# Attention and mixture-of-experts kernel: gate and table work in eleven parts, gate buffers cleared a step sooner, first and tail turns moved

## The chip, the cores and the metric

The kernel runs on one core of a Trainium2 chip. The metric is the device time of one execution in microseconds; the time before is the median of three runs, the profile is one more execution. Five engines work beside each other, each with its own instruction queue: TensorE (PE, and PEld for its weight loads), VectorE (DVE), ScalarE (ACT), GpSimd (POOL) and SyncE (SP), which here only issues DMAs. They wait for one another with semaphores written out by hand.

## The reference

Two layers over 2048 tokens of width 128 (8 sequences of 256), 16 heads of width 8. The second layer's feed-forward is a mixture of 8 experts, of which each token takes the two best:

```python
x = x + _L0_attn_ref(_layernorm(x, axis=-1), ...)        # q, k, v, softmax(q k) v, Wout, and its own residual
x = x + _L0_ffn_ref(_layernorm(x, axis=-1), ...)
# _L0_ffn_ref:  q, k with bias and rotary; attention; Wo
x1 = _layernorm(x + attn_out, g1, be1)
gate_probs = softmax(x1 @ Wg + bg)
topk_p, topk_i = top_k(gate_probs, 2);  topk_p = topk_p / sum(topk_p)
h = gelu(x1 @ W1[e] + b1[e]);  y = h @ W2[e] + b2[e]      # only the two chosen experts e count
return _layernorm(x1 + sum_e comb[e] * y[e], g2, be2)
```

All matmuls are float32 or split into a high and a low float32r part.

## The kernel before

**Attention.** There are 16 tasks: 8 sequences in each of two layers. A pipeline of steps `s` works on several tasks at once: `front` (norm, q, k, v), `load`, `mid` (row maxima of the scores, `mid_scores` on TensorE and `mid_max`, line 1183, on VectorE), `main` (`main_scores`, line 599, and the exp on ScalarE, line 825) and `tail` (`values`, line 621, z, output projection, norm, gate logits). Within a step a loop over 16 heads `h` interleaves these. `TASKS` is 16, so the last full step is `s = 15`: its main task is 15 and its tail task 14. The tail of task 15 has no step of its own and is worked off among the first blocks.

**The gate.** When tokens' logits are there, VectorE picks the two experts: `gate_scores`, `gate_first`, `gate_rest`, `gate_second`, `gate_sums`, `gate_shares`, `gate_index` and `gate_alt`, in four parts (tiles 0 to 7, 8 to 11, 12 and 13, 14 and 15; a tile is 128 tokens). In part 0 the sums are done by GpSimd (`gate_sums` there); `gate_clear` on GpSimd sets its buffers, and the first `gate_scores` waits for it (`gate_set`). TensorE counts how many earlier tokens chose an expert (`count_spots`), ScalarE makes the second share's exp (`gate_exps`; its function table is swapped in and out once blocks have begun, as these use Gelu). GpSimd then writes each token's row into a list sorted by expert in DRAM, one indirect DMA for 128 rows (`send_rows`, line 1348; 32 in all).

**The tables.** `table_counts`, `table_rows`, `table_used` on VectorE work out, for each of four phases, which expert each block of 128 rows belongs to and where it begins. Phase n gives blocks up to 9, 17, 21 and 39 once the rows of its tiles are sent. SP waits for both before it fetches the first row block of a phase (`get_rows`, line 393); it has 8 buffers, so block k also waits until block k - 8 is done.

**The blocks.** 39 blocks run as a software pipeline, `block_step(k)` on each engine. TensorE: `load_expert(k + 1)`, `up(k)` (lines 460 to 465: bias and three split matmuls), `turn_x(k + 2)` (line 447, transpose of the fetched rows), `turn_h(k - 1)` (line 477), `down(k - 2)` (lines 491 to 496). ScalarE: Gelu (line 756), copy of the turned x (747), copy of the turned h (765), scaled copy of y (774). VectorE: the low parts of x (`rest_x`, 1091, and a cast, 1092) and h (1101), then y (1110). GpSimd writes each block's output rows back with an indirect DMA (`send_y`, line 1357; four buffers).

**Where the two meet.** Before, `load_expert(0)`, `turn_x(0)` and `turn_x(1)` sit in heads 14 and 15 of the last step; the tail work of tasks 14 and 15, gate parts 2 and 3 and tables 1 to 3 sit between whole block steps, in an order written out by hand for each engine. On GpSimd the normalisation `rstd_last(15)` and the four row writes of part 2 sit ahead of output 2, those of part 3 ahead of output 8:

```python
for k in range(NBLK):
    if k == 2:
        rstd_last(tail)
        send_rows(0, 12, 14)
        send_rows(1, 12, 14)
    if k == 8:
        send_rows(0, 14, 16)
        send_rows(1, 14, 16)
    send_y(k)
```

Of the kernel before, what the change touches and what calls it, by code (L numbers as in the profile page):

```python
# [41 lines left out]
P = 128  # L42
# [47 lines left out]
def build(nc, x_in, wq_a, wk_a, wv_a, wout_a, wq_b, bq, wk_b, bk, wv_b, bv, wo_b, bo, wg, bg, w1, b1, w2, b2,  # L90
# [9 lines left out]
    with ExitStack() as ctx:  # L100
# [174 lines left out]
        totals = sb("totals", [P, EXPERTS])  # L275
# [23 lines left out]
        with nc.Block() as block:  # L299
# [110 lines left out]
            def _(pe):  # L410
# [100 lines left out]
                def block_step(k):  # L511

                    load_expert(k + 1)
                    up(k)
                    turn_x(k + 2)
                    turn_h(k - 1)
                    down(k - 2)

                for s, front, load, mid, main, tail in steps():
# [152 lines left out]
                    for h in range(HEADS):  # L672
# [26 lines left out]
                        if s == TASKS - 1:  # L699
                            if h == 9: count_spots(1)  # L700
                            if h == 14:
                                load_expert(0)
                                turn_x(0)
                            if h == 15: turn_x(1)
# [6 lines left out]

                block_step(0)
                values(tail, 3)
                tail_x1(TASKS - 2)
                block_step(1)
                tail_logits(TASKS - 2)
                tail_zt()
                block_step(2)
                tail_z2()
                block_step(3)  # L720
                tail_out()
                block_step(4)
                count_spots(2)
                block_step(5)
                pe.wait_ge(index_ready, 3)
                tail_x1(tail)
                block_step(6)
                tail_logits(tail)
                block_step(7)
# [9 lines left out]
            def _(act):  # L739
# [64 lines left out]
                for s, front, load, mid, main, tail in steps():  # L804
# [69 lines left out]
                    for h in range(HEADS):  # L874
# [19 lines left out]
                        if s == TASKS - 1:  # L894
                            if h == 7: gate_exps(1)
                            if h == 14: take_x(0)
                            if h == 15: take_x(1)
# [12 lines left out]

                unit_last(TASKS - 2)
                block_step(0)
                take_values(tail, 1)
                tail_x1(TASKS - 2)
                block_step(1)
                block_step(2)
                tail_z2()
                block_step(3)
                gate_exps(2)
                block_step(4)  # L920
                unit_last(tail)
                block_step(5)
                tail_x1(tail)
                block_step(6)
                block_step(7)
                gate_exps(3)
                for k in range(8, NBLK + 2):
                    block_step(k)
# [4 lines left out]
            def _(dve):  # L933
# [95 lines left out]
                def gate_index(part):  # L1029
# [4 lines left out]
                    if COUNT_TO[part] > tiles.stop:  # L1034
                        nc.vector.tensor_copy(totals[:], spot[part][:, tiles.stop])
# [11 lines left out]
                def table_counts(part):  # L1047
# [4 lines left out]
                    link(nc.vector.tensor_tensor(above, totals[:].unsqueeze(2).broadcast_to([P, EXPERTS, NT]),  # L1052
# [97 lines left out]
                for s, front, load, mid, main, tail in steps():  # L1150
# [76 lines left out]
                    for h in range(HEADS):  # L1227
# [25 lines left out]
                        if s == TASKS - 1:  # L1253
# [19 lines left out]
                            if h == 14: rest_x(0)  # L1273
                            if h == 15: rest_x(1)

                block_step(0)
# [6 lines left out]
                gate_scores(2)  # L1283
                gate_first(2)
                gate_rest(2)
                table_rows(1)
                block_step(3)
                tail_res()
                gate_second(2)
                gate_sums(2)  # L1290
                gate_shares(2)
                block_step(4)
                gate_index(2)
                gate_alt(2, 12, 14)
                block_step(5)
                x1_rows(tail)
                table_used(1)
                block_step(6)
# [16 lines left out]
                block_step(11)  # L1315
                table_counts(3)
                block_step(12)
                table_rows(3)
                for q in range(QUARTERS):
                    block_step(13 + q)  # L1320
                    last_base(q)
                for k in range(13 + QUARTERS, NBLK + 2):
                    block_step(k)
# [7 lines left out]
            def _(pool):  # L1331
# [28 lines left out]
                def gate_clear():  # L1360

                    for e in range(EXPERTS):
                        nc.gpsimd.memset(rank[:, e:e + 1], float(EXPERTS - e))
                    nc.gpsimd.memset(used[:], 0.0)
                    nc.gpsimd.memset(used_rows[:], 0.0)
                    nc.gpsimd.memset(d_used[:], float(REGION))
                    pool.wait_ge(parts_out[(TASKS - 1) % 2], 16 * (TASKS // 2))
                    nc.gpsimd.memset(by_two[:, 0:2], 0.0)
                    nc.gpsimd.memset(by_four[:, 0:4], 0.0)
                    nc.gpsimd.memset(earlier[:, 0], 0.0)  # L1370
                    nc.gpsimd.memset(in_qkp[:, 256:264 + (NT + 1) * EXPERTS], 0.0).then_inc(gate_set, 1)

                def gate_sums():
# [3 lines left out]
                    pool.wait_ge(gate_set, 1)  # L1377
# [34 lines left out]
                for s, front, load, mid, main, tail in steps():  # L1412
# [98 lines left out]
                    if s == TASKS - 3:  # L1511
                        gate_clear()
# [126 lines left out]
```

## Time and profile before

| | |
|---|---|
| median of 3 runs | 473.38 us (470.7 to 475.68) |
| the profiled execution's own time | 471.42 us |
| its span in the trace | 469.6 us |
| busy, share of the span | PE 85%, DVE 66%, ACT 65%, POOL 57% |
| Indirect row writes (line 1348) and block outputs (line 1357) | 32 and 39 |

Times in rows are microseconds from the span's start. In a row of a timeline stand start, duration, engine, line, operation, output <- input with shapes, the count xN of merged instructions and, in brackets, how long the engine sat idle ahead of it and whose work ended that. PEclk is the granted TensorE clock as a share of full speed.

### The profile page before, as it was taken

How to read it: one execution, taken by the hardware profiler on the slowest of the kernel's cores; microseconds unless marked ns; L12 is line 12 of the kernel's file. 1: busy time of each engine (PE TensorE's matmuls, PEld its weight loads, DVE VectorE, ACT ScalarE, POOL GpSimd, SP SyncE). 2: the span in 40 equal slices, each digit the busy share in tenths (PEclk: the TensorE clock that was granted, in tenths of full speed). 3: DMA queues.
4: the chain of work that ended last, by engine and by line, in shares of the span. 5: the costliest groups of instructions: out<-in, count | busy, mean ns of one | idle time of the engine just before them, and what ended most of it. 6: DMA issues, size and time to landing. Idle time of an engine off the chain costs nothing.

```text
span 469.6 us, 10479 instructions
## 1 busy us (share of the span) xinstructions
PE 397.2 (85%) x3147; PEld 286.8 (61%) x3147; DVE 310.4 (66%) x805; ACT 307.1 (65%) x686; POOL 267.8 (57%) x443
## 2 busy tenths in 40 slices
PE   2488998999999999999999798587878699999550
PEld 1256666667666666766766555354767599999420
DVE  2567776677777877877876877543759565555254
ACT  4546877778888787877877577453747266666322
POOL 8746644646588867579658276643254433433443
PEclk9999999999999999999999999968899899999966
DMA  4388856876454531232331200120011112111143
GB/s 117 102 235 217 247 198 128 259 247 179 101 173 119 165 108 63 58 98 55 75 102 58 70 32 19 47 63 28 25 47 54 51 47 59 42 41 41 28 163 89
DMA packets 40811, 47.54 MB, mean 101 GB/s; under 512 B 5924, under 2 KB 33955, under 8 KB 40755
## 3 DMA queue, kind: packets, MB, share of 16 engines
q1 hardware_dynamic: 38452, 42.64, 32.0%
q0 software_dynamic: 2304, 4.24, 2.8%
q8 instruction: 27, 0.44, 0.4%
q14 instruction: 28, 0.22, 0.2%
HBM read 24.10 MB, written 23.22 MB: 101 GB/s over the span
## 4 chain that ended last, share of the span: by engine, by line
PE 54%; POOL 15%; DVE 9%; issue 6%; DMA 5%; another core or an unknown queue 4%; SPq 4%; ACT 3%; POOLq 0%; ACTq 0%; DVEq 0%
PE bank L599 10%; PE bank L621 9%; PE bank L563 9%; DVE negmax L1183 4%; PE bank L491 3%; PE bank L477 3%; PE bank L463 3%; PE bank L496 3%; PE bank L541 3%; PE bank L460 2%; PE bank L581 2%; PE bank L465 2%; PE bank L637 1%; POOL parts L1457 1%
## 5 line engine op out<-in xcount | busy, mean ns | idle before, releaser
L1183 DVE TENSOR_REDUCE negmax<-bank 128x2 f32<-128x512 f32 x256 | 169.6, 685 | 65.0 <-PE bank L563 64.2
L825 ACT ACTIVATE probs<-bank 128x512 f32<-128x512 f32 x256 | 145.2, 596 | 40.1 <-PE bank L599 34.9
L599 PE MATMUL bank<-qstack,kstack 128*128 128x256 f32 x512 | 122.3, 323 | 1.7 <-DVE negmax L1183 0.8
L563 PE MATMUL bank<-kstack,qstack 96*128 96x512 f32 x256 | 104.9, 415 | 9.7 <-DVE negmax L1183 6.3
L599 PEld LDWEIGHTS bank<-qstack,kstack 128*128 128x128 f32 x512 | 83.3, 193 | 38.4 <-ACT probs L825 18.8
L1357 POOL DMA_INDIRECT expert_out<-probs,qk x39 | 38.4, 984 | 69.3 <-DVE probs L1110 67.6
L621 PE MATMUL bank<-probs,vones 128*18 128x256 f32 x1024 | 70.3, 394 | 0.7 <-issue 0.7
L563 PEld LDWEIGHTS bank<-kstack,qstack 96*128 96x128 f32 x256 | 48.9, 192 | 15.7 <-DVE negmax L1183 7.4
L621 PEld LDWEIGHTS bank<-probs,vones 128*18 128x18 f32 x1024 | 24.1, 99 | 30.2 <-issue 16.0
L810 ACT ACTIVATE qstack<-bank 32x128 fp32r<-32x128 f32 x128 | 34.3, 268 | 7.6 <-PE bank L581 5.7
L756 ACT ACTIVATE vones<-bank 128x512 f32<-128x512 f32 x39 | 23.4, 599 | 22.0 <-PE bank L465 21.9
L1091 DVE TENSOR_TENSOR kstack<-bank,kstack 128x128 fp32r<-128x128 f32 x39 | 11.4, 291 | 35.7 <-ACT kstack L747 32.8
L1101 DVE TENSOR_TENSOR kstack<-bank,kstack 128x512 fp32r<-128x512 f32 x39 | 26.9, 689 | 10.8 <-issue 3.8
L491 PE MATMUL bank<-w2s,kstack 128*128 x156 | 28.9, 309 | 2.6 <-issue 2.6
L818 ACT ACTIVATE zT<-bank 128x256 f32<-128x256 f32 x32 | 12.3, 384 | 24.5 <-PE bank L621 20.4
L765 ACT ACTIVATE kstack<-bank 128x512 fp32r<-128x512 f32 x39 | 23.5, 603 | 5.3 <-remote 4.1
L496 PE MATMUL bank<-w2s,kstack 128*128 x156 | 24.4, 280 | 0.0
L477 PE MATMUL bank<-ident,vones 128*128 128x128 f32 x156 | 24.4, 280 | 0.0
L1477 POOL TENSOR_SCALAR mt<-negmax 128x16 fp32r<-128x16 f32 x32 | 7.1, 221 | 30.0 <-DVE negmax L1183 29.2
L491 PEld LDWEIGHTS bank<-w2s,kstack 128*128 128x128 f32 x156 | 21.8, 196 | 2.9 <-issue 2.9
L1446 POOL TENSOR_TENSOR qk<-qk,rope 128x512 f32<-128x512 f32 x8 | 10.3, 1284 | 22.1 <-DVE qkp L1174 22.1
L774 ACT ACTIVATE probs<-bank,qstack 128x128 f32<-128x128 f32 x30 | 11.1, 370 | 15.5 <-PE bank L496 8.6
(211 smaller groups left out, 747.0 us busy)
## 6 DMA issues: line engine op xcount, KB each, us to landing
slots<-rows SPq DMA_DIRECT2D x17, 520.0 KB, 5.1
qk_parts<-parts SPq DMA_DIRECT2D x16, 512.0 KB, 2.7
qstack<-qk_parts SPq DMA_DIRECT2D x48, 128.0 KB
kstack<-qk_parts SPq DMA_DIRECT2D x192, 32.0 KB
w_raw<-L_ffn_W SPq DMA_DIRECT2D x16, 256.0 KB, 5.5
w1h<-expert_out SPq DMA_DIRECT2D x4, 512.0 KB, 5.2
qstack<-slots SPq DMA_DIRECT2D x30, 65.0 KB, 1.8
out<-probs SPq DMA_DIRECT2D x4, 256.0 KB, 2.3
```

Source lines behind the costliest of these rows:

```text
L477: mm = nc.tensor.transpose(ht_bank[k % 2][:, c * P:c * P + P], hs[k % NX][:, c * P:c * P + P], ident[:])
L491: nc.tensor.matmul(y_bank[k % 2][:, 0:2 * D], hh[k % NX][:, c * P:c * P + P], w2s[:, e, c].rearrange("p a d -> p (a d)"), start=(c == 0), ...
L496: mm = nc.tensor.matmul(y_bank[k % 2][:, 0:D], hl[k % NX][:, c * P:c * P + P], w2s[:, e, c, 0, :], start=False, stop=(c == FC - 1))
L563: nc.tensor.matmul(row_bank(mid, h)[:], q[0:BIAS_ROW, h // GH, i * P:i * P + P], k[0:BIAS_ROW, two:two + 2, :], start=True, stop=True).the ...
L599: mm = nc.tensor.matmul(st_bank[n % 3][:, i * SEQ:i * SEQ + SEQ], kstack[main % 3][:, head, i * P:i * P + P], qstack[main % 3][:, head // ...
L621: mm = nc.tensor.matmul(pv_bank[QUAD * j:QUAD * j + 2 * VCOLS, half * SEQ:half * SEQ + SEQ], vones[t % NV][:, i, GH * half + j, odd * VCOL ...
L765: nc.scalar.activation(hh[k % NX], ht_bank[k % 2][:], ACT.Copy).then_inc(hh_done, 1)
L810: last = nc.scalar.activation(qstack[t % 3][BIAS_ROW:P, 2 * half + g, i * P:i * P + P], front_bank[at:at + SLOT, 0:P], ACT.Copy)
L825: nc.scalar.activation(probs[:, n % NP].rearrange("p i t -> p (i t)"), st_bank[n % 3][:], ACT.Exp, scale=SCALE).then_inc(exp_done, 1)
L1101: nc.vector.tensor_tensor(hl[k % NX], ht_bank[k % 2][:], hh[k % NX].bitcast(F32), ALU.subtract).then_inc(hl_done, 1)
L1183: nc.vector.tensor_reduce(negmax[mid % 2][:, two:two + 2, i], row_bank(mid, h)[:].rearrange("p (j t) -> p j t", j=2), AX.X, ALU.max, negat ...
L1357: pool.indirect_dma_start(y_dram, bass.IndirectOffsetOnAxis(ap=give[:, k:k + 1], axis=0), ys[k % NY], None, bounds_check=TOP * TOKENS - 1, ...
```

## The change

- TensorE: `load_expert(0)`, `turn_x(0)`, `turn_x(1)` leave heads 14 and 15 and stand behind the last score; the last `values`, `tail_x1(14)` stand ahead of block 0. `block_step` takes a function `between` that it calls behind `up(k)`: the tail's `tail_zt`, `tail_z2`, `tail_out` and the last `tail_logits` go inside blocks 2, 3, 4 and 7. `count_spots(2)` and `tail_x1(15)` come a block later.
- ScalarE and VectorE: the same order. On VectorE gate parts 2 and 3 and tables 1 to 3 are cut into smaller groups, one behind each of blocks 2 to 15; `table_rows(2)` comes behind block 12 (was 9), `table_rows(3)` behind 15 (was 12), `x1_rows(15)` behind 10 (was 5). `totals` gets one slot per part.
- GpSimd: `gate_clear` moves to the step before, ahead of `front_vbias`; three of its memsets, which need other buffers free, move into `gate_sums`. The last `rstd_last` and the row writes of parts 2 and 3 come one or two outputs later.

```diff
-        totals = sb("totals", [P, EXPERTS])
+        totals = sb("totals", [P, len(PHASES), EXPERTS])
...
-                def block_step(k):
+                def block_step(k, between=None):
                     load_expert(k + 1)
                     up(k)
+                    if between:
+                        between()
                     turn_x(k + 2)
...
-                            if h == 14:
-                                load_expert(0)
-                                turn_x(0)
-                            if h == 15: turn_x(1)
...
+                load_expert(0)
+                turn_x(0)
+                values(tail, 3)
+                turn_x(1)
+                tail_x1(TASKS - 2)
                 block_step(0)
-                values(tail, 3)
-                tail_x1(TASKS - 2)
                 block_step(1)
                 tail_logits(TASKS - 2)
-                tail_zt()
-                block_step(2)
-                tail_z2()
-                block_step(3)
-                tail_out()
-                block_step(4)
+                block_step(2, tail_zt)
+                block_step(3, tail_z2)
+                block_step(4, tail_out)
+                block_step(5)
                 count_spots(2)
-                block_step(5)
+                block_step(6)
                 pe.wait_ge(index_ready, 3)
                 tail_x1(tail)
-                block_step(6)
-                tail_logits(tail)
-                block_step(7)
+                block_step(7, lambda: tail_logits(tail))
                 block_step(8)
                 block_step(9)
                 count_spots(3)
...
+                take_x(0)
                 unit_last(TASKS - 2)
+                take_values(tail, 1)
+                take_x(1)
+                tail_x1(TASKS - 2)
                 block_step(0)
-                take_values(tail, 1)
-                tail_x1(TASKS - 2)
                 block_step(1)
                 block_step(2)
+                block_step(3)
                 tail_z2()
-                block_step(3)
+                block_step(4)
                 gate_exps(2)
-                block_step(4)
+                block_step(5)
                 unit_last(tail)
-                block_step(5)
+                block_step(6)
                 tail_x1(tail)
-                block_step(6)
                 block_step(7)
+                block_step(8)
                 gate_exps(3)
...
+                rest_x(0)
+                rest_x(1)
                 block_step(0)
                 x1_rows(TASKS - 2)
                 block_step(1)
...
                 tail_z()
                 block_step(2)
                 gate_scores(2)
+                table_rows(1)
+                block_step(3)
                 gate_first(2)
                 gate_rest(2)
-                table_rows(1)
-                block_step(3)
                 tail_res()
+                block_step(4)
                 gate_second(2)
                 gate_sums(2)
+                block_step(5)
                 gate_shares(2)
-                block_step(4)
                 gate_index(2)
+                block_step(6)
                 gate_alt(2, 12, 14)
-                block_step(5)
-                x1_rows(tail)
                 table_used(1)
-                block_step(6)
+                block_step(7)
                 tail_logits(tail)
                 gate_scores(3)
                 gate_first(3)
                 gate_rest(3)
-                block_step(7)
+                block_step(8)
                 gate_second(3)
                 gate_sums(3)
+                block_step(9)
                 gate_shares(3)
-                block_step(8)
-                gate_alt(3, 14, 16)
-                table_counts(2)
-                block_step(9)
-                table_rows(2)
                 gate_index(3)
                 block_step(10)
+                x1_rows(tail)
+                gate_alt(3, 14, 16)
+                block_step(11)
+                table_counts(2)
+                block_step(12)
+                table_rows(2)
+                block_step(13)
                 table_used(2)
-                block_step(11)
+                block_step(14)
                 table_counts(3)
-                block_step(12)
+                block_step(15)
                 table_rows(3)
...
+                    nc.gpsimd.memset(in_qkp[:, 256:264 + (NT + 1) * EXPERTS], 0.0).then_inc(gate_set, 1)
+                def gate_sums():
+                    tiles = GATE_TILES[0]
+                    n = tiles.stop
                     pool.wait_ge(parts_out[(TASKS - 1) % 2], 16 * (TASKS // 2))
                     nc.gpsimd.memset(by_two[:, 0:2], 0.0)
                     nc.gpsimd.memset(by_four[:, 0:4], 0.0)
...
                     if s == TASKS - 3:
-                        gate_clear()
                         gate_sums()
...
+                        if front == TASKS - 1:
+                            gate_clear()
                         front_vbias()
...
                 for k in range(NBLK):
-                    if k == 2:
+                    if k == 3:
                         rstd_last(tail)
+                    if k == 4:
                         send_rows(0, 12, 14)
                         send_rows(1, 12, 14)
-                    if k == 8:
+                    if k == 9:
                         send_rows(0, 14, 16)
```

## Rows read from the trace of the kernel before

**Rows 1.** TensorE's line 460, the first matmul of `up`, from 377 to 437 us

```profile
L460 PE MATMUL bank<-kstack,qstack x24: 442/445/455, 377.7 to 435.2; 128*128 x24
```

**Rows 2.** Busy time by stretch: columns are stretch, length, engines, PEclk, DMA share, GB/s

```profile
316.00:376.00 60.00, 45.55 (x281) 37.66 (x282) 37.08 (x168) 31.79 (x70) 24.80 (x28) 0.91 0.14 41
376.00:437.00 61.00, 61.00 (x441) 55.54 (x440) 34.21 (x98) 39.41 (x97) 23.64 (x25) 1.00 0.16 45
```

**Rows 3.** Waits of TensorE, 314.7 to 376 us: total us, times, longest us

```profile
PE bank L447 <- DVE kstack L1091: 6.0, 3, 4.6
PE bank L491 <- issue: 2.6, 1, 2.6
PE bank L666 <- ACT x1t L869: 1.9, 1, 1.9
...
PE bank L426 <- DVE v_raw L990: 1.4, 1, 1.4
```

**Rows 4.** Timeline of ScalarE, instructions that waited for TensorE or for an unnamed source

```profile
284.43 0.60 ACT L825 ACTIVATE probs<-bank 128x512 f32<-128x512 f32 x1 [1.04 <-PE bank L599]
...
323.67 0.39 ACT L818 ACTIVATE zT<-bank 128x256 f32<-128x256 f32 x1 [4.12 <-remote]
...
348.68 0.60 ACT L765 ACTIVATE kstack<-bank 128x512 fp32r<-128x512 f32 x1 [4.12 <-remote]
...
369.48 0.37 ACT L774 ACTIVATE probs<-bank,qstack 128x128 f32<-128x128 f32 x1 [6.03 <-remote]
```

**Rows 5.** Timeline of GpSimd: last writes of three trains of indirect DMAs

```profile
321.00 0.96 POOL L1348 DMA_INDIRECT slots<-parts,index  x1 [0.30 <-issue]
...
346.57 1.00 POOL L1357 DMA_INDIRECT expert_out<-probs,qk  x1 [0.31 <-issue]
...
365.81 0.96 POOL L1348 DMA_INDIRECT slots<-probs,index  x1 [0.30 <-issue]
```

**Rows 6.** Timeline of VectorE in the step of task 13

```profile
258.89 0.22 DVE L961 TENSOR_REDUCE best<-logits 128x8 f32<-128x64 f32 x1 [2.77 <-POOL qkp L1371]
```

**Rows 7.** Timeline of TensorE in the step of task 13

```profile
260.15 0.51 PE L563 MATMUL bank<-kstack,qstack 96*128 96x512 f32 x1 [1.84 <-DVE negmax L1183]
```

**Rows 8.** Timeline of GpSimd, first memsets of `gate_clear`

```profile
257.01 0.30 POOL L1363 MEMSET rank<- 128x1 f32 x8
```

**Rows 9.** Timeline of ScalarE at the transition: last exp, table load, first Gelu

```profile
315.62 0.60 ACT L825 ACTIVATE probs<-bank 128x512 f32<-128x512 f32 x1
...
317.50 1.28 ACT L756 ACT_TABLE_LOAD   x1
318.79 0.60 ACT L756 ACTIVATE vones<-bank 128x512 f32<-128x512 f32 x1
```

**Rows 10.** Timeline of VectorE: one block's work back to back, and what follows

```profile
352.52 0.29 DVE L1091 TENSOR_TENSOR kstack<-bank,kstack 128x128 fp32r<-128x128 f32 x1
...
353.65 0.17 DVE L981 TENSOR_TENSOR qkp<-qk,second 128x16 f32<-128x16 f32 x1
```

**Rows 11.** Timeline of VectorE: first and last instruction of a group between two blocks

```profile
336.07 0.41 DVE L1207 TENSOR_TENSOR res<-bank,r_b 128x256 f32<-128x256 f32 x1
...
338.89 0.16 DVE L1003 TENSOR_TENSOR tags<-share,rows 128x2 f32<-128x2 f32 x1
```

**Rows 12.** Timeline of TensorE: starts of block steps 3, 7, 8, 13 and 14

```profile
331.68 0.48 PE L460 MATMUL bank<-kstack,qstack 128*128 x1
...
345.15 0.48 PE L460 MATMUL bank<-kstack,qstack 128*128 x1
...
350.85 0.49 PE L460 MATMUL bank<-kstack,qstack 128*128 x1
...
366.38 0.45 PE L460 MATMUL bank<-kstack,qstack 128*128 x1
...
374.92 0.73 PE L460 MATMUL bank<-kstack,qstack 128*128 x1
```

**Rows 13.** Busy time and granted clock of one stretch, columns as in the second group

```profile
372.20:375.50 3.30, 3.30 (x16) 3.20 (x16) 2.87 (x11) 1.21 (x3) 0.98 (x1) 0.50 0.25 71
```

More of the change, by code:

```diff
@@ L895, in _ @@
                             if h == 7: gate_exps(1)
-                            if h == 14: take_x(0)
-                            if h == 15: take_x(1)
                     if s < -1:
@@ L909, in block_step @@
                     take_y(k - 2)
+                take_x(0)
                 unit_last(TASKS - 2)
+                take_values(tail, 1)
+                take_x(1)
+                tail_x1(TASKS - 2)
                 block_step(0)
-                take_values(tail, 1)
-                tail_x1(TASKS - 2)
                 block_step(1)
                 block_step(2)
+                block_step(3)
                 tail_z2()
-                block_step(3)
+                block_step(4)
                 gate_exps(2)
-                block_step(4)
+                block_step(5)
                 unit_last(tail)
-                block_step(5)
+                block_step(6)
                 tail_x1(tail)
-                block_step(6)
                 block_step(7)
+                block_step(8)
                 gate_exps(3)
-                for k in range(8, NBLK + 2):
+                for k in range(9, NBLK + 2):
                     block_step(k)
@@ L1034, in gate_index @@
                     if COUNT_TO[part] > tiles.stop:
-                        nc.vector.tensor_copy(totals[:], spot[part][:, tiles.stop])
+                        nc.vector.tensor_copy(totals[:, part], spot[part][:, tiles.stop])
                     link(nc.vector.tensor_tensor(cand[:, tiles], spot[part][:, tiles], route[:, CONST_BASE:CONST_BASE + EXPERTS].unsqueeze(1).broadcast_to(
@@ L1051, in table_counts @@
                     steps_at = CONST_STEP if part == len(PHASES) - 1 else CONST_FULL
-                    link(nc.vector.tensor_tensor(above, totals[:].unsqueeze(2).broadcast_to([P, EXPERTS, NT]),
+                    link(nc.vector.tensor_tensor(above, totals[:, part].unsqueeze(2).broadcast_to([P, EXPERTS, NT]),
                                                  route[:, steps_at:steps_at + NT].unsqueeze(1).broadcast_to([P, EXPERTS, NT]), ALU.is_ge))
@@ L1272, in _ @@
                             if h == 9: gate_index(1)
-                            if h == 14: rest_x(0)
-                            if h == 15: rest_x(1)
+                rest_x(0)
+                rest_x(1)
                 block_step(0)
@@ L1302, in _ @@
                 gate_rest(3)
-                block_step(7)
+                block_step(8)
                 gate_second(3)
                 gate_sums(3)
+                block_step(9)
                 gate_shares(3)
-                block_step(8)
-                gate_alt(3, 14, 16)
-                table_counts(2)
-                block_step(9)
-                table_rows(2)
                 gate_index(3)
                 block_step(10)
+                x1_rows(tail)
[5 more added lines that the diff above has]
+                block_step(13)
                 table_used(2)
-                block_step(11)
+                block_step(14)
                 table_counts(3)
-                block_step(12)
+                block_step(15)
                 table_rows(3)
                 for q in range(QUARTERS):
-                    block_step(13 + q)
+                    block_step(16 + q)
                     last_base(q)
-                for k in range(13 + QUARTERS, NBLK + 2):
+                for k in range(16 + QUARTERS, NBLK + 2):
                     block_step(k)
@@ L1366, in gate_clear @@
                     nc.gpsimd.memset(d_used[:], float(REGION))
[L1367 to L1370, printed above, removed]
                     nc.gpsimd.memset(in_qkp[:, 256:264 + (NT + 1) * EXPERTS], 0.0).then_inc(gate_set, 1)
@@ L1376, in gate_sums @@
                     n = tiles.stop
-                    pool.wait_ge(gate_set, 1)
+                    pool.wait_ge(parts_out[(TASKS - 1) % 2], 16 * (TASKS // 2))
+                    nc.gpsimd.memset(by_two[:, 0:2], 0.0)
+                    nc.gpsimd.memset(by_four[:, 0:4], 0.0)
+                    link(nc.gpsimd.memset(earlier[:, 0], 0.0))
                     pool.wait_ge(both_picked, TOP)
```

## The prediction

> **What bounds the kernel now.** I read the page first, then TensorE's block steps and waits, then the timelines of the stretch that the change touches. From 377 us on 24 block steps begin between 377.7 and 435.2 us [rows 1], one every 57.5 / 23 = 2.50 us, and TensorE is busy for all of 61 us; between 316 and 376 us it is busy for only 45.6 of 60 [rows 2]. So that stretch, where gate and table work is mixed into the first blocks, can still be shortened; behind it only TensorE's own work counts. Its longest waits there are 6.0 (three turns, one of them 4.6), 2.6, 1.9 and 1.4 us [rows 3].
>
> Who is late in them? In three places ScalarE waits 4.12, 4.12 and 6.03 us, until 323.67, 348.68 and 369.48 us, for something that the profile cannot name ("remote") [rows 4]. Its instructions wait for TensorE work that, by its own rows, was issued long before. Each wait falls into a train of row writes by GpSimd or ends within 3 us of its last write: the train of eight ends at 321.96 us; the second (four row writes, then block outputs) still runs at 346.57 us; the last row write of the third ends at 366.77 us [rows 5]. I read this as TensorE's semaphore updates being held while such a train runs. That is an inference. The change leaves the number and the size of these writes as they are.
>
> So of TensorE's 14.4 idle us some 9.1 go with the held updates (2.6, 1.9 and the 4.6), and some 5.3 with work ahead of the wanted instruction on VectorE or ScalarE. The change can remove the second kind; the first it can only move.
>
> **The change, part by part.**
>
> *Gate buffers a step sooner.* In the step of task 13 VectorE's first gate instruction waits 2.77 us for GpSimd's memsets [rows 6], and TensorE then 1.84 us for VectorE [rows 7]. With the memsets in the step before, that wait goes. VectorE is nearly full in this step, so TensorE gains between 1.84 and 2.77 us. GpSimd pays about 0.5 us earlier (0.30 us for eight of the memsets [rows 8], the others estimated at 0.2), ahead of its v-bias and of the step's second mask; the max rows on TensorE can start some 0.2 us late, less where VectorE has slack. I take 2.4, nearer the upper end, because the score that waited can then start right behind the matmul ahead of it. What follows, the row writes of this and the next two steps too, moves up with it.
>
> *First turns behind the last score.* Removed: a turn, a copy and a subtraction inside each of the last two heads. The last exp, at 315.62 us [rows 9], starts 0.27 us sooner, since no copy of block 0 sits ahead of it. The last `values` and `tail_x1` move ahead of block 0: TensorE waits about 1.0 us for that exp (over at about 315.9), then runs `values` (16 matmuls, estimated at 1.06 us at full clock and 1.9 at half), the second turn and the transposes, and `up(0)` begins at about 317.4 us. Behind it stands a new wait: the first Gelu needs its table, a load of 1.28 us [rows 9]. Before, it ran beside `up(0)`; now ScalarE first does the values copy, block 1's copy and x1t, so it loads from about 318.2 to 319.4 us, and `turn_x(3)` waits some 1.0 us for the copy behind the Gelu. Behind `tail_zt`, now inside block 2 and waiting for VectorE's logits, stand `turn_x(4)`, `turn_h(1)` and `down(0)`; ScalarE and VectorE wait for these. With nothing held, `up(3)` follows at about 324.4 us, against 331.68 [rows 12]: 7.3 us sooner. If updates are held until 323.65 us as now, VectorE's logits come at about 325.7, the z turn at 325.8, `down(0)` is over at 327.6, a half-clock stretch adds 0.6: `up(3)` at 328.2, 3.5 us sooner. I take 3.5, since the train that seems to hold them is unchanged; the bounds are -1 (the second rival) and 7.3.
>
> Of the table load a page speaks too: the Trainium skill (ScalarE: Activation LUTs, What ACT_TABLE_LOAD costs) gives about 2.66 us for each switch, load and drain together. The trace has the load at 1.28 us and the Gelu right behind it [rows 9], so it does not show that drain. By the page the switch would cost 1.4 us more here, and the sum below would be 463.6 instead of 462.2.
>
> *Eleven parts, and tail turns inside blocks.* A block costs VectorE 1.13 us back to back (352.52 to 353.65 [rows 10]), so 1.4 of every 2.50 us are free. Before, one lump between two blocks runs from 336.07 to 339.05 us, 3.0 us [rows 11]. In the new order no lump is above about 2.4 us, and most are 1.1 to 1.6. From `up(3)` at 331.68 to `up(14)` at 374.92 us there are 43.24 us for 11 steps [rows 12]: 27.5 at 2.50 each, about 2.0 for five groups of small tail matmuls (estimated at 0.4 each), and 13.7 lost. The second hold took 3.2 of these (step 7 is 5.70 us long), the third 6.0 (step 13, 8.54 us [rows 12]; half clock included, [rows 13]). The wait of `count_spots` for the sums took 1.4 [rows 3], with 0.3 around it; it goes, since the sums now stand a block ahead. The remaining 2.8 I put to steps behind VectorE's lumps; they go too. New here are the z turn (0.2) and small waits, since VectorE's lumps average 1.54 us against 1.4 free and ScalarE goes twice to the Exp table and back in these blocks: I put them at 1.0, between 0 and 2.5. So 3.2 + 6.0 + 1.2 = 10.4 of 13.7 stay: a gain of 3.3 us, between 1.8 and 4.5.
>
> *Costed at nothing.* `totals` with four slots makes the same copies. GpSimd's rsqrt, one block later, is ready about when ScalarE reaches the unit work behind block 5; without that cover it costs up to 0.9 us. Tables 2 and 3 come three blocks later: row 17's fetch waits for table 2 in SP's queue, and the fetches of rows 18 to 20 behind it. The table is ready about 4.6 us after `up(12)` starts; issue and landing take some 3.0; `turn_x(17)` comes 3 x 2.50 + 1.0 = 8.5 us after `up(12)`. That is a cover of 0.9 us; each us that VectorE is later beyond it costs one. The last row writes wait for `x1_rows`, now behind block 10, with block outputs 9 to 12 queued behind them on GpSimd; `take_y(13)`, which needs output 9's buffer, comes about 3 us after that lands.
>
> **The sum.** 2.4 + 3.5 + 3.3 = 9.2 us off the profiled execution's 471.4 (its span of 469.6 and 1.8 around it): 462.2. The median of the runs shown is 473.38, larger by a factor 1.004: 464.
>
> **Rivals.** *Holds shrink.* Behind an early train, at 284.43 us, ScalarE waits 1.04 us for TensorE [rows 4], so a hold has no fixed price. If the three vanished, 3.8 + 3.2 + 6.0 = 13 us more would go: 451; half of that: 458. Against it: every train behind 312 us has one.
>
> *The gain is swallowed at the transition.* If the first hold covers the last `values`, the copy waiting for it stands at the head of ScalarE's queue, with block 1's copy, x1t and the table load behind it. They then run one by one after 323.65 us, and `up(3)` comes at about 332.7, 1 us later than now instead of 3.5 sooner; with the 2.5 of small waits: 470. For it: the wait's end is set by the train, not by TensorE. Against it: ScalarE's wait began at 323.67 - 4.12 = 319.55 us, and `values` would be over by 317.1 to 317.9.
>
> *Slower: longer trains.* Place: GpSimd's queue in blocks 5 to 14. The row writes start later against the blocks, so more block outputs can join the two trains, up to five more with four output buffers. Price: 1.3 us of hold per write (1.00 and 0.31 [rows 5]), 6.5 us; with 4.5 lost at the transition and two more half-clock stretches of 3.3 us at half pay [rows 13], 14.3 us are lost against the forecast: 478. It decides against the change once holds grow by 9.2 us in all, seven writes. Against it: TensorE's stop also stops new outputs, so a train starves itself.
>
> **Chances.** Forecast, 460 to 468: 0.56. Holds shrink, 451 to 459: 0.14. Swallowed, 468 to 473: 0.18. Slower, 474 to 482: 0.12. The range 454 to 473 leaves out the last and the lower part of the second, under 0.2. A measurement of this kernel can tell about 1% from no change (468.6 and 478.1). Faster: 0.56 + 0.14 + 0.03 = 0.73; same 0.19; slower 0.08.
>
> **What would show it.** Right: the 2.77 and 1.84 us waits of task 13's step gone, and all up to the last step about 2.4 us sooner; no wait of `count_spots` for the sums; no turn waiting for VectorE's subtraction except in a hold; `up(14)` about 9 us sooner, and from there 2.50 us a step as before. Wrong: ScalarE's remote waits much shorter or longer than 4 to 6 us, or at other blocks; a wait for row 17 or 21; steps behind 14 above 2.50 us; `up(0)` later than 318 us less the early gain.

## The result, and the profile after

The kernel after takes 471.7 us in the median of 36 runs, the kernel before 474.6 us in as many beside them: a ratio of 0.9924, 95% interval 0.9906 to 0.9942, or 3.6 us sooner. The ratio is that of the fast runs, so it differs from that of the two medians, in which five slow runs of the kernel after count too (2.9 us). The forecast was 9.2 us (464 us). The profiled execution's span is 467.1 us (before: 469.6).

The first term came as forecast. The wait of VectorE for GpSimd's memsets [rows 6] is 0.21 us instead of 2.77, and the matmul of [rows 7] starts at 259.35 us without one. VectorE's timeline in the step of task 13, after:

```profile
257.29 0.22 DVE L959 TENSOR_REDUCE best<-logits 128x8 f32<-128x64 f32 x1 [0.21 <-POOL qkp L1368]
```

At 256 us this execution stood 0.95 us behind the one before (the same `values` begins at 256.76 instead of 255.81). It fell behind in code that the change doesn't touch: between 80 and 88 us its clock was granted at 0.79 of full speed (before: 1.00). So the 1.58 us that it leads by at 285 us are a gain of 2.5.

Behind that hardly more is won. Busy time by stretch, after (columns as in [rows 2]):

```profile
316.00:376.00 60.00, 48.46 (x275) 42.09 (x276) 35.81 (x158) 32.97 (x71) 24.27 (x28) 0.83 0.14 40
376.00:437.00 61.00, 61.00 (x443) 55.69 (x442) 36.96 (x110) 39.28 (x96) 23.32 (x24) 1.00 0.17 45
```

TensorE is busy for 2.9 us longer in the 60, but at a granted clock of 0.83 instead of 0.91. Its waits between 311.7 and 374 us:

```profile
PE bank L447 <- DVE kstack L1089: 5.2, 2, 3.5
PE bank L447 <- issue: 3.8, 2, 2.1
PE bank L491 <- issue: 1.6, 1, 1.6
...
PE bank L660 <- DVE index L1039: 0.8, 1, 0.8
```

The long waits at the turns are there as in [rows 3], at other places. The wait of `count_spots` for the sums (1.4 us) is gone. Below, a hold is what the prediction inferred: an update by TensorE reaches the engine that waits for it late. ScalarE's timeline says where this happens now (compare [rows 4]):

```profile
302.71 0.60 ACT L822 ACTIVATE probs<-bank 128x512 f32<-128x512 f32 x1 [4.54 <-remote]
...
316.15 0.38 ACT L815 ACTIVATE zT<-bank 128x256 f32<-128x256 f32 x1 [3.25 <-remote]
...
349.51 0.37 ACT L771 ACTIVATE probs<-bank,qstack 128x128 f32<-128x128 f32 x1 [3.86 <-remote]
...
367.24 0.60 ACT L762 ACTIVATE kstack<-bank 128x512 fp32r<-128x512 f32 x1 [2.89 <-PE bank L477]
...
370.20 0.37 ACT L771 ACTIVATE probs<-bank,qstack 128x128 f32<-128x128 f32 x1 [2.36 <-PE bank L496]
```

For the last two the profile names TensorE itself, but the matmuls that the first of them waits for were over at 363.97 us, 3.3 us before it started. The wait that ended at 323.67 us now ends at 316.15, at the copy of the last `values`: the place of the second rival. Block steps 3, 9, 10, 13 to 16 of TensorE, after (compare [rows 12]):

```profile
328.55 0.45 PE L460 MATMUL bank<-kstack,qstack 128*128 x1
...
347.59 0.45 PE L460 MATMUL bank<-kstack,qstack 128*128 x1
355.99 0.77 PE L460 MATMUL bank<-kstack,qstack 128*128 x1
...
364.78 0.45 PE L460 MATMUL bank<-kstack,qstack 128*128 x1
369.40 0.49 PE L460 MATMUL bank<-kstack,qstack 128*128 x1
375.19 0.70 PE L460 MATMUL bank<-kstack,qstack 128*128 x1
377.95 0.45 PE L460 MATMUL bank<-kstack,qstack 128*128 x1
```

Step 3 begins 3.1 us sooner than before and step 9 7.0 us sooner (354.61 before); but step 9 is 8.40 us long, since TensorE stood for 3.5 us and then ran at half clock (granted 0.50 from 352.2 to 358.5 us), and step 16 is only 2.3 us ahead. From there each step takes 2.50 us, as forecast.

### The profile page after: what moved, and what is told of

The parts are those of the page before. It is cut to its first block, busy times and chain, and to the rows that moved or that the text cites. A ratio compares the mean times of both kernels' runs of the same rounds, so it can differ in the third digit from the quotient of the medians.

```text
span 467.1 us, 10479 instructions
## 1 busy us (share of the span) xinstructions
PE 400.5 (86%) x3147; PEld 290.2 (62%) x3147; DVE 310.5 (66%) x805; ACT 307.3 (66%) x686; POOL 267.5 (57%) x443
## 4 chain that ended last, share of the span: by engine, by line
PE 57%; POOL 15%; DVE 8%; issue 7%; DMA 4%; SPq 4%; ACT 3%; another core or an unknown queue 2%; POOLq 0%; ACTq 0%; DVEq 0%
PE bank L601 10%; PE bank L565 9%; PE bank L623 9%; PE bank L477 4%; DVE negmax L1181 4%; PE bank L463 4%; PE bank L491 4%; PE bank L496 4%; PE bank L543 3%; PE bank L460 2%; PE bank L583 2%; PE bank L465 2%; PE bank L639 1%; DMA w_raw<-L_ffn_W 1%
## 5 line engine op out<-in xcount | busy, mean ns | idle before, releaser
L623 PE MATMUL bank<-probs,vones 128*18 128x256 f32 x1024 | 69.0, 388 | 1.6 <-ACT probs L822 0.8
L477 PE MATMUL bank<-ident,vones 128*128 128x128 f32 x156 | 25.6, 290 | 0.0
L1446 POOL TENSOR_TENSOR qk<-qk,rope 128x512 f32<-128x512 f32 x8 | 10.3, 1286 | 22.2 <-DVE qkp L1172 22.2
L477 PEld LDWEIGHTS bank<-ident,vones 128*128 128x128 f32 x156 | 20.0, 150 | 3.0 <-issue 0.2
```

Of the source, the lines that this page charges most:

```text
L477: mm = nc.tensor.transpose(ht_bank[k % 2][:, c * P:c * P + P], hs[k % NX][:, c * P:c * P + P], ident[:])
L623: mm = nc.tensor.matmul(pv_bank[QUAD * j:QUAD * j + 2 * VCOLS, half * SEQ:half * SEQ + SEQ], vones[t % NV][:, i, GH * half + j, odd * VCOL ...
```

## The experiments

All ratios are to the kernel before, measured beside each run. Line numbers in the fences are those of the kernel run.

**The three edits alone.** Each is put into the kernel before, on each engine with the lines of the change's own diff. Their cores:

```diff
 # clear_alone (GpSimd)
-                        gate_clear()
                         gate_sums()
+                        if front == TASKS - 1:
+                            gate_clear()
                         front_vbias()
 # turns_alone (TensorE; ScalarE and VectorE alike)
-                            if h == 14:
-                                load_expert(0)
-                                turn_x(0)
-                            if h == 15: turn_x(1)
-                block_step(0)
+                load_expert(0)
+                turn_x(0)
                 values(tail, 3)
+                turn_x(1)
                 tail_x1(TASKS - 2)
+                block_step(0)
 # parts_alone (TensorE; the order of parts on VectorE as in the change)
-                tail_zt()
-                block_step(2)
+                block_step(2, tail_zt)
```

> The kernel before with one edit, the gate buffers cleared a step sooner. Forecast's first term: 2.4 us sooner, ratio 0.995, with the waits of 2.77 us (VectorE) and 1.84 us (TensorE) in the step of task 13 gone. Rival, from the profile after, which stands only 1.6 us ahead at 300 us: ratio 0.997.

Measured: 0.995, interval 0.992 to 0.9979: 2.4 us sooner.

> The kernel before with one edit, the first turns and the last values ahead of block 0. Forecast's second term: 3.5 us sooner, 0.9925. What the profile after suggests: block 0 starts 1.6 us sooner, and the updates held under the train of eight row writes stay in the way: 1.5 us sooner, 0.997. Rival, gain swallowed: 1 us later, 1.002.

Measured: 1.0024, interval 0.9992 to 1.0057: 1.1 us slower by the middle value. The interval includes 1, so no loss is shown; the 3.5 us sooner of the forecast lies outside it. ScalarE's timeline at the transition:

```profile
316.17 0.38 ACT L817 ACTIVATE zT<-bank 128x256 f32<-128x256 f32 x1 [3.32 <-remote]
316.45 0.27 ACT L746 ACTIVATE kstack<-bank 128x128 fp32r<-128x128 f32 x1
317.63 0.56 ACT L868 ACTIVATE x1t<-bank,vecs 128x256 f32<-128x256 f32 x1 [0.90 <-remote]
318.21 1.28 ACT L755 ACT_TABLE_LOAD   x1
320.46 0.60 ACT L755 ACTIVATE vones<-bank 128x512 f32<-128x512 f32 x1 [0.96 <-PE bank L465]
```

The copy of `values`, the second block's copy, x1t and the table load stand in one row behind the held update, in the order that the second rival gave. The first Gelu then waits 0.96 us more, until 320.46 us, for block 0, whose matmuls were over at 314.96 us: a second hold.

> The kernel before with the eleven parts and the tail turns inside blocks, nothing else. Forecast's third term: 3.3 us sooner, 0.993. Theory after the result: the trains of row writes in blocks 4 to 9 hold TensorE's updates as long as before, the half clock behind them included, and eat the gain: between 0.5 us sooner and 1 us later, 0.999 to 1.002, with ScalarE waiting some 4 and 6 us (remote). Rival: the new order itself costs, with waits on VectorE in blocks without a train; then 1.002 or more.

Measured: 0.996, interval 0.9931 to 0.9989: 1.9 us sooner. The three ratios multiply to 0.9934; the whole change has 0.9924.

**One part undone.** `after_old_turns` is the kernel after with turns and `values` back in their old places.

> The kernel after with one part undone, the first turns and the last values back in their old places. From the single edits (0.995 and 0.996, product 0.991) it should be as fast as after or 1 us faster: 0.989 to 0.993. Rival, that the turns do bring their 3.5 us once the other two are in: 0.998 or more.

Measured: 0.9896, interval 0.9848 to 0.9944. It is 1.3 us ahead of the kernel after by the middle values, but the intervals overlap. In the traces step 3 begins 19.76 us behind TensorE's `count_spots(1)` without the turns, and 21.49 with them. The other pair says the opposite: 22.96 in the kernel before, 22.18 in `turns_alone`. Where trains hold, single executions differ by as much as that (`clear_alone`, with the same order there as the kernel before, has 21.66), so these four numbers don't decide it.

**The row writes left out.** In both kernels, with SP's wait for these writes:

```diff
-                        send_rows(0, 8, 12)
-                        send_rows(1, 8, 12)
...
-                        send_rows(0, 12, 14)
-                        send_rows(1, 12, 14)
...
-                        send_rows(0, 14, 16)
-                        send_rows(1, 14, 16)
```

> The kernel before without the sixteen row writes of tiles 8 to 15 (those rows stay zero, so the experts' share of these tokens is left out; expert_out is zeroed by four early transfers so that it is defined). If the trains of row writes are what holds TensorE's updates behind 310 us, ScalarE's remote waits of 4.12, 4.12 and 6.03 us go and with them 13 to 16 us: ratio 0.966 to 0.973. Rival, that the waits belong to the new order of work at the transition and not to the writes: above 0.985.

> The kernel after without the same sixteen row writes (same part left out). Theory, that holds swallow what the change gains behind 310 us: against the run of before without them it is 2.4 + 5 to 7.3 + 3.3 = 10.7 to 13 us sooner, ratio to the kernel before 0.942 to 0.950. Rival, that the new order of turns and parts is worth little by itself: only 2.4 to 5 us sooner than that run, 0.957 or more.

Measured: 0.9781 (0.973 to 0.9832) and 0.9647 (0.9603 to 0.9691). So these writes cost 10.3 us before, less than the 13 to 16 expected, and the change is worth 6.3 us without them (0.9781 - 0.9647 = 0.0134 of 472), between the two theories in us and on the rival's side by the ratio. By the two intervals the 6.3 us are uncertain by about 3. No remote wait is left behind 312 us in either.

**What holds.** Probes in the steady steps of the kernel after, where a step takes 2.50 us, with writes into unused memory ahead of a block output (shortened; one execution of each):

```
for what in {18: "ww", 22: "www", 26: "wwww", 31: "wwwwww"}.get(k, ""):     # probe_train_length
for what in {18: "wwwww", 23: "ooooo", 28: "wpp" * 4 + "w", 34: "p" * 14}.get(k, ""):  # probe_train_kind
    # w: a row write   o: the same, all indices outside   p: a memset of 128x192
send_y(k)
```

> The kernel after with additional row writes into unused memory in the steady block steps: 2 ahead of block output 18, 3 ahead of 22, 4 ahead of 26, 6 ahead of 31. Theory, that a hold needs a train: the steps stay at 2.50 us behind 2 writes, and behind 4 and 6 ScalarE waits 2 to 5 us; 3 is open. Rival, each write holds for itself: waits in proportion, about 0.5 to 1.3 us for each write, from 2 on. Rival, that holds come from the gate and table work in the early blocks: 2.50 us throughout, 467 to 470 in all.

ScalarE's remote waits behind the trains of 3, 4 and 6:

```profile
408.45 0.60 ACT L765 ACTIVATE kstack<-bank 128x512 fp32r<-128x512 f32 x1 [3.34 <-remote]
424.90 0.37 ACT L774 ACTIVATE probs<-bank,qstack 128x128 f32<-128x128 f32 x1 [5.18 <-remote]
443.11 0.37 ACT L774 ACTIVATE probs<-bank,qstack 128x128 f32<-128x128 f32 x1 [5.84 <-remote]
```

By the starts of `up`, the steps over 2.50 us cost 0.8 us for 2 added writes, 4.9 for 3, 5.0 for 4 and 8.0 for 6, half clock behind the hold included (3: steps of 6.30 and 3.63 us). With the block output on either side a train of four costs little and one of five costs 4.9 (two more outputs went out shortly ahead of it): not in proportion, and with no gate work anywhere near.

> The kernel after with additional operations of GpSimd in the steady block steps: five row writes ahead of block output 18, five whose indices all lie outside (descriptors, no data) ahead of 23, five with two short memsets behind each ahead of 28, and only fourteen memsets ahead of 34. If it is issuing descriptors back to back that holds, 18 and 23 show waits of 3 to 5 us and 28 little; if the bytes do it, 23 shows none and 28 as much as 18; if GpSimd being busy does it, 34 shows one too.

GpSimd's train of writes whose indices all lie outside, and the padded one:

```profile
414.77 0.97 POOL L1581 DMA_INDIRECT dump<-rows,mt  x1 [0.30 <-issue]
...
434.84 0.96 POOL L1578 DMA_INDIRECT dump<-rows,index  x1 [0.30 <-issue]
435.80 0.59 POOL L1584 MEMSET mt<- 128x192 f32 x2
436.67 0.96 POOL L1578 DMA_INDIRECT dump<-rows,index  x1 [0.28 <-POOL mt L1584]
```

ScalarE, behind the first train, the one without data, and the outputs queued behind the padded one:

```profile
400.38 0.37 ACT L776 ACTIVATE probs<-bank,qstack 128x128 f32<-128x128 f32 x1 [4.32 <-remote]
404.01 0.60 ACT L758 ACTIVATE vones<-bank 128x512 f32<-128x512 f32 x1 [3.27 <-remote]
...
423.67 0.37 ACT L776 ACTIVATE probs<-bank,qstack 128x128 f32<-128x128 f32 x1 [5.25 <-remote]
446.48 0.37 ACT L776 ACTIVATE probs<-bank,qstack 128x128 f32<-128x128 f32 x1 [2.18 <-remote]
```

Busy time around the padded train:

```profile
434.00:443.00 9.00, 9.00 (x66) 8.10 (x65) 5.14 (x16) 5.62 (x14) 7.35 (x14) 1.00 0.28 67
443.00:452.00 9.00, 6.10 (x43) 5.13 (x41) 2.30 (x7) 3.57 (x9) 5.02 (x6) 0.96 0.13 44
```

Five writes back to back cost 8.2 us, five that move no data 7.6: the bytes are not it. With two memsets behind each (0.9 us) the same writes pass with TensorE fully busy, while GpSimd is busy for 7.35 of 9 us. The hold follows only when five block outputs, late by then, go out back to back (from 443.43 to 449.5 us). What holds is the issue of one indirect DMA right behind another. The fourteen memsets alone came at 454.1 us, when only one block step (458.1 us) was still to begin, and tell little.

**Spreading and pacing.** First spread without pauses (`late_rows_spread`):

```diff
-                    if k == 4:
-                        send_rows(0, 12, 14)
-                        send_rows(1, 12, 14)
-                    if k == 9:
-                        send_rows(0, 14, 16)
-                        send_rows(1, 14, 16)
+                    if 4 <= k < 8:
+                        send_rows((k - 4) // 2, 12 + (k - 4) % 2, 13 + (k - 4) % 2)
+                    if 9 <= k < 13:
+                        send_rows((k - 9) // 2, 14 + (k - 9) % 2, 15 + (k - 9) % 2)
                     send_y(k)
```

> The kernel after with one edit: the eight last row writes go out one ahead of each block output (blocks 4 to 7 and 9 to 12) instead of in two trains of four. Theory, that a hold needs a train: ScalarE's remote waits of 3.86, 2.89 and 2.36 us behind 345 us vanish, and 6 to 9 us go: ratio to the kernel before 0.974 to 0.980. Rival, that each write holds updates by itself or that the bytes do it: the waits are only spread, ratio 0.990 to 0.995. Rival, that the rows now land too late: a wait for row 17 or 21 on TensorE, ratio above 0.995.

Measured: 0.9856, interval 0.9818 to 0.9894: 6.8 us sooner than before, and less than expected. Where a row write and an output that is already waiting alternate, four go back to back after all (360.14 to 364.9 us, 367.43 to 372.2); ScalarE still waits 2.33 us until 365.91 and 2.30 until 371.67. So a pause has to be put in (shortened):

```
def rest_rows(k, a, b):
    for i in range(a, b):
        send_rows(k, i, i + 1)
        for _ in range(2): link(nc.gpsimd.memset(mt[:, 0:3].bitcast(F32), 0.0))
# the train of eight: rest_rows(0, 8, 12); rest_rows(1, 8, 12)
# the last eight rows, each by rest_rows, ahead of block outputs 4, 5, 7, 8, 10, 11, 13, 15
# (after_paced_sooner: 4, 5, 7, 8, 10, 11, 12, 13)
# after_paced_all also, at the start of the last full step:
for i in range(2, 8):
    pool.wait_ge(st_ready, HEADS * (TASKS - 1) + 2 * (i - 2) + 1)
    send_rows(1, i, i + 1)
```

> The kernel after with its sixteen last row writes paced: behind each of them two short memsets on GpSimd (0.9 us), and the last eight spread over block outputs 4 to 15. Theory, that only writes issued back to back hold: no remote wait of ScalarE above 1.5 us behind 312 us, and nearly the time of after without these writes (0.9647): 0.963 to 0.972. Rival, that every row write costs wherever it stands: 0.980 or more. Rival, outputs now late: a wait of ScalarE or VectorE for an output buffer, or TensorE for row 21: 0.972 to 0.980.

> As the run before, and the six row writes at the start of the last full step one for each two heads of scores. If that train holds like the later ones, ScalarE's wait of 4.5 us there and TensorE's 4.9 us until 303.6 us go, with the half clock behind them: 4 to 7 us more, 0.950 to 0.962. Rival, that this wait is VectorE's or ScalarE's own work: no change against the run before.

Measured: 0.9721 (0.9666 to 0.9776) and 0.9616 (0.9571 to 0.9662). The second lies where the theory had it, the first at the edge, where the third rival also shows: TensorE waits 2.43 us for row 21. In `after_paced_all` no remote wait above 1.2 us is left behind 280 us, and ScalarE's wait of 4.54 us in the last full step is gone. TensorE's waits there, 296 to 400 us:

```profile
PE bank L447 <- DMA qstack<-slots: 5.2, 2, 2.7
PE bank L460 <- issue: 1.1, 4, 0.3
...
PE bank L652 <- ACT z L858: 0.6, 1, 0.6
```

The largest are two turns that wait for their fetched row, one of them for row 21 at 369.07 us, whose fetch waits for the last row write.

> As the run with all late trains paced, with the first turns and last values in their old places. Theory, that the turns bring something only where nothing is held (1.9 us between the two runs without late rows): 1.5 to 2.5 us slower than with the new turns, 0.004 to 0.005 in ratio. Rival, that they never do: equal or faster.

> The kernel before with the same pacing of all 22 late row writes as in after_paced_all, nothing else of the change. If holds took what the change gained, then with nothing held the whole change is worth 2.4 + 1.9 + 1.8 = 6 us: ratio 0.973 to 0.977 here, against 0.9616 there. Rival, that the change is worth its 3.6 us in any case: 0.968 to 0.970.

> The run before_paced with the first turns behind the last score, nothing else of the change. Theory, that this edit lost 1.1 us alone because its values fell into the hold of the train of eight: 1.5 to 2.5 us faster than before_paced, 0.003 to 0.005 in ratio, block 3 started that much sooner. Rival, that the new wait for the last exp and the Gelu's table behind the values copy costs it: equal or up to 1 us slower.

Measured: 0.9647 (0.96 to 0.9694), 0.9749 (0.9707 to 0.979), 0.973 (0.9684 to 0.9777). With every train paced and all rows written the whole change is worth 6.3 us (0.9749 - 0.9616 = 0.0133 of 472), again uncertain by about 3, and against 3.6 us with the holds. In the traces a part of it comes by row 21. TensorE waits for it in both, and in `before_paced` half clock follows (granted 0.50 from 374.3 us on; 1.00 in `after_paced_all`):

```profile
374.30 0.47 PE L447 MATMUL bank<-ident,qstack 128*128 128x128 f32 x1 [3.36 <-DMA qstack<-slots]
369.07 0.33 PE L447 MATMUL bank<-ident,qstack 128*128 128x128 f32 x1 [2.54 <-DMA qstack<-slots]
```

From step 14 to step 21 that makes 24.85 us against 22.03, 2.8 of the 6.1 us by which these two traces differ between `count_spots(1)` and the last step. The kernels without the late rows have no such wait, so that both pairs give 6.3 may be chance in part.

For the turns alone the intervals overlap in both pairs, while both point to a gain (0.9 and 1.5 us, at or under the lower end of what was expected). The traces say the same in each: step 3 begins 18.33 us behind `count_spots(1)` with them against 19.59 without (before, paced), 16.59 against 17.84 (after, paced), some 1.25 us sooner twice.

> The run after_paced_all with the last two row writes at block outputs 12 and 13 instead of 13 and 15. There TensorE waits 2.54 us for row 21, whose fetch waits for the last row write: that wait goes, 2 to 3 us, ratio 0.954 to 0.958. Rival, that the denser writes hold again or delay the outputs: 0.961 or more.

Measured: 0.9484, interval 0.9444 to 0.9524, 448 us: faster than expected, and faster than both kernels. The wait for row 21 is gone. Its trace is 4.1 us shorter than that of `after_paced_all`, but 1.7 of these it leads by at `count_spots(1)` already (299.61 against 301.33 us), ahead of the edit. Step 19 gives 2.8 (2.52 against 5.30 us), and the other steps lose 0.4. Between 316 and 376 us TensorE is busy for 57.5 of 60 us, at full clock:

```profile
316.00:376.00 60.00, 57.52 (x395) 50.13 (x395) 45.83 (x189) 40.37 (x94) 36.89 (x58) 1.00 0.21 58
```

TensorE still waits 2.6 us for a fetched row ahead of 320 us; the row writes of the last full step, now later, would explain it, which wasn't tried.

## Why the prediction was right and wrong

*Gate buffers a step sooner, 2.4 us: right.* 2.4 us alone, 2.5 in the trace.

*First turns behind the last score, 3.5 us: the step that failed.* Alone it brings nothing that can be told from zero (1.1 us slower, near the lower bound of -1), and 3.5 us lies outside its interval. The failing step is "if updates are held until 323.65 us as now", together with the argument against the second rival, that ScalarE's wait began at 319.55 us and `values` would be over before. One train holds more than once, and what it holds first depends on what stands there. The train starts at 310.34 us, as far behind `count_spots(1)` as before (3.28 us; before 3.32). But `values` now comes right behind its start: the matmuls were over at 313.1 us, and the copy that waits for them starts at 316.15. Then came the chain that the rival named, copy, copy, x1t and table load, until 318.75 us. Then ScalarE met the second hold: the first Gelu starts at 320.45 us, though the matmuls of block 0 were over at 315.05, and the turn behind it waits until 321.68. So the update of `values`, which the prediction let pass ahead of the hold, was held itself.

That the hold is the cause is seen in these waits; its share in time is shown less well. With the trains paced the same edit starts step 3 about 1.25 us sooner in both pairs; under the holds one pair of traces has it 1.7 us later, the other 0.8 sooner. The bound of 7.3 us "with nothing held" was too high as well: in `before_paced_turns` step 3 comes 18.33 us behind `count_spots(1)` instead of 22.96, which is 4.6 us, and 3.4 of these come without the turns (19.59 in `before_paced`).

*Eleven parts, 3.3 us: smaller, and not where the sum had it.* Alone it gives 1.9 us, just inside the bounds of 1.8 to 4.5; its interval (0.5 to 3.3 us) has the 3.3 at its end. But the gain was to come behind `up(3)`, and none is seen there: from `up(3)` to `up(16)` it takes 48.77 us in `parts_alone` and 49.40 in the kernel after (328.55 to 377.95), against 48.58 before and 49.13 in `clear_alone`. In `parts_alone` step 3 itself comes sooner, 19.74 us behind `count_spots(1)` against 22.96 and 21.66 in the two traces with the old order. The mis-sized term is "3.2 + 6.0" for the two holds in the blocks. The third cost 5.7 us in the kernel after (steps 13 to 15: 4.62, 5.79 and 2.76), about the 6.0. The second cost 7.2 (steps 9 and 10: 8.40 and 3.78) instead of 3.2, since TensorE stood for 3.5 us and fell to half clock, which it had not done at that hold before (granted 1.00 from 349.5 to 354.5 us). Steps 8 and 9 before, right behind that hold, took 3.76 and 3.73 us, 2.5 over, which the prediction did not count to it; whether they belong to it was not tried. The wait of `count_spots` did go; a new one of 0.8 us for VectorE's index came at `tail_x1`.

*The reading of the waits: right, and it was the larger matter.* That trains of GpSimd's writes hold TensorE's updates was an inference; the probes and the paced kernels show it. The prediction took the holds as given and summed the change around them, but where they strike shifts with the order of work. By the middle values they swallowed 6.3 - 3.6 = 2.7 us of what the change is worth; with the 6.3 uncertain by about 3, that size is not shown.

*Rivals.* "Swallowed at the transition" came nearest. Its terms, with the 2.5 of small waits, were 2.4 - 1 + 1.8 = 3.2 us, the single edits measured 2.4, -1.1 and 1.9, and 0.9924 of 473.38 is 469.8 us, its 470. In part that is luck: it had one hold until 323.65 us with the whole chain behind it, where the chain was over at 318.75 and a second hold followed. "Holds shrink" came true only where the trains were paced. "Longer trains" did not happen: the second train in the blocks has four row writes and two outputs, as before. The edits costed at nothing showed no cost: there is no wait for row 17 or 21 in the kernel after.

## What to carry to other kernels

Where engines wait for something that a profile can't name, find what is common to these waits and test that first: here pauses between GpSimd's late indirect writes were worth more (11.9 us in `before_paced`) than the reordering of three engines. A hold that comes with a train of transfers is no constant in a sum; work that moves against the train meets it elsewhere, so price each part by where the held update then stands in its consumer's queue. Time the edits of one change singly, for a total can hide an edit that brings nothing. And take several traces before a difference of a microsecond in one of them counts.

## What the runs showed of the hardware that was not expected

Indirect DMAs issued by GpSimd back to back (0.97 us each, 0.30 us apart) hold TensorE's semaphore updates, and ScalarE and VectorE stand. In the kernel after, ScalarE's copy of y waits 3.86 us, until 349.51, for matmuls that were over at 345.24 us, while TensorE went on until 348.7; no update of TensorE is recorded between 345.04 and 349.49 us, then six arrive within 0.31 us. That silence alone proves little, since the record misses some updates of other engines there too; the starts of the waiting instructions carry the claim. Not every engine's updates stand: in the same stretch a copy by ScalarE frees VectorE at once.

```profile
345.06 0.60 ACT L762 ACTIVATE kstack<-bank 128x512 fp32r<-128x512 f32 x1 [0.92 <-PE bank L477]
345.69 0.69 DVE L1099 TENSOR_TENSOR kstack<-bank,kstack 128x512 fp32r<-128x512 f32 x1 [1.10 <-issue]
```

The landings are not late: the row writes of that train land 2.1 to 2.4 us after their issue, the last like the first. The Trainium skill (Perfetto Trace Analysis, DMA Instruction — SWDGE (GPSIMD)) says that such an instruction's profiled end is that of generating its descriptors, not of moving the data. The probe agrees: writes that move nothing take 0.97 us, like the others (0.96), and ScalarE's longest wait behind them is no shorter (5.25 us, 4.32 behind the others). What in the chip keeps the updates back was not measured.
